# Token rows loaded ready-made, projection weights in three loads, constants issued by ScalarE, ones products in two waits, in a one-layer image transformer

## What was changed

- Loads: ScalarE issues the constants and the bias row, SyncE the rest, beginning with the patches of tile 0. The projection weights come in three loads with a wait each. Gain, position and shift or class token come as rows (344 KB in place of 56 KB), the output bias as rows (114 KB); GpSimd adds two of them into `pos`.
- TensorE: the products that spread token rows and output bias and the one of the projection bias are gone. The projection bias is a third row of the centring product. There are ten warm-up products rather than twelve, one product on ones after the first transposes and two more around the norm rows of tile 2.
- Order: `turned_rows(1)` comes ahead of `centre(0)`, `norm_rows(1)` ahead of `turned_rows(2)`, the moments of tiles 1 and 2 earlier on VectorE; the values product and the query product of block and tile 0 change places.
- The scaling of tile 2's patches is split between ScalarE and GpSimd. The sums of the output bias and of the output weights pass from ScalarE to VectorE, and the largest value of the int8 weights is taken later.
- At the end the last transposed block of the attention output and the last quantised tile go through two banks in halves (the latter's second half is read by VectorE), `ff(1)` runs ahead of `qt(2)`, and `largest(2)` ahead of `row_mean_of(2)`.

```diff
--- before.py
+++ after.py
@@ -197,23 +195,23 @@
...
-    PE_ORDER = ([("proj", 0), ("proj", 1), ("proj", 2), ("ht", 0), ("k", 0), ("q", 0), ("ht", 1), ("v", 0), ("k", 1)]
+    PE_ORDER = ([("proj", 0), ("proj", 1), ("proj", 2), ("ht", 0), ("k", 0), ("v", 0), ("ht", 1), ("q", 0), ("k", 1)]
                 + [("score", 0), ("ht", 2), ("q", 1), ("k", 2), ("score", 1), ("pt", 0), ("q", 2), ("v", 1), ("pv", 0)]
...
                 + [("ot", 0), ("ot", 1), ("pt", 3), ("wo", 0), ("ot", 2), ("pv", 3), ("wo", 1), ("ot", 3), ("fq", 0)]
-                + [("wo", 2), ("qt", 0), ("fs", 0), ("qt", 1), ("ff", 0), ("qt", 2), ("ff", 1), ("ff", 2)])
+                + [("wo", 2), ("qt", 0), ("fs", 0), ("qt", 1), ("ff", 0), ("ff", 1), ("qt", 2), ("ff", 2)])
...
+    HALVES = (("ot", BLOCKS - 1), ("qt", TILES - 1))
...
-        for part in ((0, 1) if unit[0] == "pt" else (0,)):
+        for part in ((0, 1) if unit[0] == "pt" or unit in HALVES else (0,)):
@@ -235,18 +233,17 @@
...
-            sp.dma_start(consts_sb[:], consts).then_inc(s_const, 16)
-            sp.dma_start(rowv[:], row_vecs).then_inc(s_rowv, 16)
             load_columns(0)
-            for part in range(2):
-                half = KC // 2
-                sp.dma_start(wraw[:, half * part:half * (part + 1), :].rearrange("p k d -> p (k d)"),
-                             w_proj[:, half * part * D:half * (part + 1) * D]).then_inc(s_wproj[part], 16)
-            sp.dma_start(toks[:], token_source).then_inc(s_toks, 16)
+            for part in range(3):
+                third = KC // 3
+                sp.dma_start(wraw[:, third * part:third * (part + 1), :].rearrange("p k d -> p (k d)"),
+                             w_proj[:, third * part * D:third * (part + 1) * D]).then_inc(s_wproj[part], 16)
             load_columns(1)
+            sp.dma_start(tokr[:].rearrange("p a d -> p (a d)"), token_rows).then_inc(s_tokr, 16)
             load_columns(2)
             sp.dma_start(wa[:, 0:3].rearrange("p w k d -> p (w k d)"), w_attn[:, 0:3 * DC * D]).then_inc(s_wqkv, 16)
             sp.dma_start(wa[:, 3].rearrange("p k d -> p (k d)"), w_attn[:, 3 * DC * D:]).then_inc(s_wo, 16)
+            sp.dma_start(bo[:], bo_rows).then_inc(s_bo_load, 16)
             sp.dma_start(ft[:].rearrange("p k d -> p (k d)"), ffn_t).then_inc(s_ffn, 16)
             for t in range(TILES):
@@ -277,16 +274,18 @@
...
+            def last_scaled_half():
+                t, half = TILES - 1, KC // 2
                 pool.wait_ge(s_xc[t], 16)
-                pool.tensor_tensor(xg[t][:], xc[t][:], sm[:, G1:G1 + KC].unsqueeze(2).to_broadcast([P, KC, ROWS[t]]),
+                pool.tensor_tensor(xg[t][:, half:, :], xc[t][:, half:, :],
+                                   sm[:, G1 + half:G1 + KC].unsqueeze(2).to_broadcast([P, half, ROWS[t]]),
                                    ALU.mult).then_inc(s_xg[t], 1)
...
-                pool.tensor_tensor(musig[0:r, t, 1:2], above[1][0:r, t:t + 1], powers[0:r, 0:1],
-                                   ALU.pow).then_inc(s_musig, 1)
+                pool.tensor_tensor(musig[0:r, t, 1:3], above[1][0:r, t:t + 1].to_broadcast([r, 2]),
+                                   powers[0:r, 0:1].to_broadcast([r, 2]), ALU.pow).then_inc(s_musig, 1)
@@ -363,9 +362,12 @@
...
+            pool.wait_ge(s_tokr, 16)
+            pool.tensor_tensor(pos[:], tokr[:, 1, :], tokr[:, 2, :], ALU.add).then_inc(s_pos, 1)
+            deviation_of_patches(1)
             root(2, 0)
-            scaled_patches(2)
-            deviation_of_patches(1)
+            pool.wait_ge(s_h, 1)
+            last_scaled_half()
             root(3, 0)
             deviation_of_patches(2)
             root(2, 1)
@@ -383,6 +385,8 @@
...
+            act.dma_start(consts_sb[:], consts).then_inc(s_const, 16)
+            act.dma_start(sc[SC + 2:SC + 3, :], row_vecs).then_inc(s_rowv, 16)
...
+            def first_scaled_half():
+                t = TILES - 1
+                act.wait_ge(s_xc[t], 16)
+                for k in range(KC // 2):
+                    act.activation(xg[t][:, k, :], xc[t][:, k, :], ACT.Copy,
+                                   scale=sm[:, G1 + k:G1 + k + 1]).then_inc(s_xg_half, 1)
@@ -440,6 +452,10 @@
                 act.wait_ge(s_qt_mm, t + 1)
                 if t == 0:
                     act.wait_ge(s_clear, 6)
+                if ("qt", t) in HALVES:
+                    act.activation(qT[:, t, 0, 0:ROWS[t]], ps[:, bank_of["qt", t, 0], 0:ROWS[t]], ACT.Identity,
+                                   bias=minus_round[:]).then_inc(s_qt, 1)
+                    return
                 act.activation(qT[:, t, :, 0:ROWS[t]],
                                ps[:, bank_of["qt", t, 0], 0:DC * P].rearrange("p (c n) -> p c n", c=DC)
                                [:, :, 0:ROWS[t]], ACT.Identity, bias=minus_round[:]).then_inc(s_qt, 1)
@@ -493,36 +510,16 @@
                 act.activation(devm[0:r, t, :], dev[0:r, t, :], ACT.Identity,
                                bias=row_mean[0:r, t:t + 1]).then_inc(s_devm, 1)
-            def output_sums():
-                act.wait_ge(s_wo, 16)
-                for c in range(DC):
-                    act.activation(summed[:], wa[:, 3, c, :], ACT.Copy, accum_out=wsum[:, c:c + 1]).then_inc(s_wsum, 1)
-                    act.wait_ge(s_wsum, c + 1)
-            def token_evac():
-                act.wait_ge(s_spread, 1)
-                act.activation(gain[:], ps[0:MAXR, SPREAD_BANK, D:2 * D], ACT.Copy).then_inc(s_gain, 1)
-                act.activation(pos[:], ps[0:MAXR, SPREAD_BANK, 0:D], ACT.Copy).then_inc(s_pos, 1)
-            def bo_evac():
-                act.wait_ge(s_bo_mm, 1)
-                act.activation(bo[:], ps[0:MAXR, BO_BANK, 0:D], ACT.Copy, accum_out=bsum[:]).then_inc(s_bo, 1)
             musig_evac(0)
             sc_evac()
-            token_evac()
+            first_scaled_half()
             musig_evac(1)
-            bo_evac()
+            musig_evac(2)
             ht_evac(0)
-            musig_evac(2)
-            output_sums()
             k_evac(0)
+            v_evac(0)
+            ht_evac(1)
             q_evac(0)
-            ht_evac(1)
-            v_evac(0)
             k_evac(1)
             ht_evac(2)
@@ -601,60 +600,48 @@
                         pe.matmul(ps[:, bank_of[key], 0:P], ones[:], ones[:], start=True, stop=True)
                 return bank_of[key]
-            def proj(t, part):
+            def proj(t, part, chunks=None):
...
                     bank("proj", t, 0)
-                    pe.wait_ge(s_xg[t], 1)
+                    if t < TILES - 1:
+                        pe.wait_ge(s_xg[t], 1)
                     if t == 0:
                         pe.wait_ge(s_proj_rows, 3)
-                if t == 0:
-                    pe.wait_ge(s_wproj[part], 16)
-                for k in range(part * KC // 2, (part + 1) * KC // 2):
+                if t == TILES - 1 and part == 1:
+                    pe.wait_ge(s_xg[t], 1)
+                for k in chunks or range(part * KC // 2, (part + 1) * KC // 2):
+                    if t == 0 and k % 2 == 0:
+                        pe.wait_ge(s_wproj[k // 2], 16)
+                    if t == TILES - 1 and part == 0:
+                        pe.wait_ge(s_xg_half, k + 1)
                     mm = pe.matmul(ps[0:PROJ_COLS[t], bank_of["proj", t, 0], 0:D], xg[t][:, k, :], wraw[:, k, :],
-                                   start=(t > 0 and k == 0), stop=(t == 0 and k == KC - 1))
+                                   start=(k == 0), stop=(t == 0 and k == KC - 1))
                 if t == 0 and part == 1:
                     mm.then_inc(s_proj_const, 1)
-            def projection_bias():
-                bank("proj", 0, 0)
-                pe.wait_ge(s_rowv, 16)
-                pe.wait_ge(s_sel, 1)
-                pe.matmul(ps[0:SC + 2, bank_of["proj", 0, 0], 0:D], sel[:], rowv[:, 0:D], start=True, stop=False)
+            def ones_products(n, k_bank):
+                for _ in range(n):
+                    pe.matmul(ps[:, k_bank, 0:P], ones[:], ones[:], start=True, stop=True)
...
             def turned_rows(t):
                 if t == 0:
                     pe.wait_ge(s_const, 16)
                 pe.wait_ge(s_xc[t], 16)
-                if t == 2:
-                    pe.wait_ge(s_gain, 1)
-                    pe.wait_ge(s_pos, 1)
                 for part in range(2):
                     for k in range(KC // 2):
...
-            def token_rows():
-                pe.wait_ge(s_toks, 16)
-                pe.matmul(ps[0:MAXR, SPREAD_BANK, 0:D], toks[:, D:], toks[:, 0:D], start=True, stop=True)
-                pe.matmul(ps[0:MAXR, SPREAD_BANK, D:2 * D], ones[0:1, 0:MAXR], rowv[:, D:2 * D], start=True,
-                          stop=True).then_inc(s_spread, 1)
-            def bo_rows():
-                pe.matmul(ps[0:MAXR, BO_BANK, 0:D], ones[0:1, 0:MAXR], rowv[:, 2 * D:3 * D], start=True,
-                          stop=True).then_inc(s_bo_mm, 1)
             def norm_rows(t):
```

(140 more changed lines are left out.)

8 lines of the change are left out of this document (1 added, 7 removed).

## The computation

```python
patches = x.reshape(b, C, h, P, w, P).transpose(0, 2, 4, 3, 5, 1).reshape(b, h * w, P * P * C)
z = _layernorm(patches, ln1_g, ln1_b)
z = jnp.einsum('bnp,pe->bne', z, W_proj) + b_proj          # 768 -> 256
z = _layernorm(z, ln2_g, ln2_b)
h = jnp.concatenate([cls, z], axis=1) + pos_emb            # 37 tokens
# attention: 16 heads of 16, causal, scores minus the distance of the tokens
h = h + softmax(Q @ K.T / 4 + decay) @ V @ Wo.T + bo       # Q, K, V from layernorm(h)
# int8 product: rows of layernorm(h) and the columns of rhs are scaled by absmax / 127 and rounded
h = h + (round(lhs / lhs_scale) @ round(rhs / rhs_scale)) * lhs_scale * rhs_scale
```

## Where the time went without the edit

| measure | value |
|---|---|
| device time, median of 3 | 57.97 us (57.8 to 58.05) |
| profiled execution, its own time | 57.82 us |
| its span (slowest core, core 4) | 56.2 us; the cores lie between 55.0 and 56.2 |
| mean granted TensorE clock of that core | 0.993 |
| busy: PE, PEld, DVE, ACT, POOL | 47.1, 36.9, 31.6, 25.9, 30.8 us |
| chain that ended last | PE 38%, DVE 24%, issue 15%, DMA 11% |

### Its profile

One profiled execution on the slowest core, in us unless ns is written; L12 is line 12 of the kernel. 1 busy time (PEld: TensorE's weight loads), 2 busy tenths in 40 slices (PEclk: granted clock), 3 DMA queues, 4 the chain that ended last, 5 costly groups with the idle time before them and its releaser, 6 DMA issues.

```text
span 56.2 us, 1775 instructions; the slowest of 8 cores (55.0 to 56.2 us)
## 1 busy us (share of the span) xinstructions
PE 47.1 (84%) x560; PEld 36.9 (66%) x560; DVE 31.6 (56%) x95; ACT 25.9 (46%) x75; POOL 30.8 (55%) x61
## 2 busy tenths in 40 slices
PE   0999379999999989999997989999999997964200
PEld 0998327548874646788696789798899784822100
DVE  1150392066995886777784560293854189766620
ACT  2600000034003137097869978267579954595200
POOL 3997935500982143340899488788890024267600
PEclk9999999999999999999999999999999999999997
DMA  0288989988800000000000000000000000000042
GB/s 0 70 83 251 206 241 271 284 252 243 313 35 0 17 0 0 0 0 0 0 0 12 12 0 0 12 0 0 0 12 0 0 0 0 12 6 0 23 120 79
DMA packets 1711, 3.59 MB, mean 64 GB/s; under 512 B 206, under 2 KB 805, under 8 KB 1702
## 3 DMA queue, kind: packets, MB, share of 16 engines
q1 hardware_dynamic: 1702, 3.47, 23.4%
HBM read 3.16 MB, written 0.31 MB: 62 GB/s over the span
## 4 chain that ended last, share of the span: by engine, by line
PE 38%; DVE 24%; issue 15%; DMA 11%; POOL 2%; SPq 2%; DVEq 2%; ACT 1%; POOLq 0%; ACTq 0%
DMA wraw<-w_proj 11%; PE ps L748 6%; PE ps L715 5%; PE ps L704 5%; PE ps L614 5%; DVE st L871 5%; PE ps L763 4%; DVE h L920 3%; DVE mv L877 3%; PE ps L736 2%; DVE st L863 2%; POOL rstd L326 2%; PE ps L784 2%; PE ps L729 2%; DVE zscale L985 2%
## 5 line engine op out<-in xcount | busy, mean ns | idle before, releaser
L326 POOL TENSOR_TENSOR rstd<-above,powers 111x1 f32<-111x1 f32 (+1 forms) x9 | 5.0, 556 | 10.1 <-DVE above L886 9.7
L614 PE MATMUL ps<-wraw,xg 128*111 128x256 f32 (+1 forms) x36 | 8.7, 385 | 0.4 <-DMA wraw<-w_proj 0.4
L614 PEld LDWEIGHTS ps<-wraw,xg 128*111 128x111 f32 (+1 forms) x36 | 5.9, 172 | 2.6 <-issue 1.3
L395 ACT ACTIVATE musig_t<-ps 2x111 f32<-2x111 f32 (+1 forms) x3 | 0.7, 246 | 13.2 <-PE ps L657 13.1
L704 PE MATMUL ps<-hT,wa 128*128 128x111 f32 (+1 forms) x48 | 6.2, 278 | 0.2 <-ACT KK L411 0.2
L704 PEld LDWEIGHTS ps<-hT,wa 128*128 128x128 f32 x48 | 5.7, 191 | 0.9 <-issue 0.9
L809 PE MATMUL ps<-ones 128*128 128x128 f32 x24 | 4.3, 356 | 1.4 <-POOL ones L347 1.4
L411 ACT ACTIVATE KK<-ps,bkm,consts_sb 128x111 f32<-128x111 f32 (+1 forms) x12 | 4.2, 435 | 2.0 <-PE ps L704 2.0
L809 PEld LDWEIGHTS ps<-ones 128*128 128x128 f32 x24 | 4.1, 269 | 1.4 <-issue 1.4
L936 DVE TENSOR_REDUCE mx<-ps 101x16 f32<-101x592 f32 x4 | 3.1, 774 | 2.4 <-PE ps L736 2.3
L715 PE MATMUL ps<-wa,hT 128*37 128x128 f32 x64 | 4.4, 278 | 0.0
(11 more groups left out here) (116 smaller groups left out, 102.6 us busy)
## 6 DMA issues: line engine op xcount, KB each, us to landing
wraw<-w_proj SPq DMA_DIRECT2D x2, 384.0 KB, 6.3
wa<-w_attn SPq DMA_DIRECT2D x1, 768.0 KB, 10.6
xc<-x_cols SPq DMA_DIRECT2D x2, 333.0 KB, 8.1
wa<-w_attn SPq DMA_DIRECT2D x1, 256.0 KB, 10.5
ft<-ffn_t SPq DMA_DIRECT2D x1, 256.0 KB, 10.3
out<-res SPq DMA_DIRECT2D x2, 112.0 KB, 1.9
xc<-x_cols SPq DMA_DIRECT2D x1, 222.0 KB, 4.6
consts_sb<-consts SPq DMA_DIRECT2D x1, 93.0 KB, 2.3
```

The costliest lines, as they stand in the source:

```text
L326: ins = pool.tensor_tensor(rstd[n][0:r, t:t + 1], above[n][0:r, t:t + 1], powers[0:r, 1:2], ALU.pow)
L614: mm = pe.matmul(ps[0:PROJ_COLS[t], bank_of["proj", t, 0], 0:D], xg[t][:, k, :], wraw[:, k, :], start=(t > 0 and k == 0), stop=(t == 0 and ...
```

## On the chip

Change in run time: -2.8%.

The changed kernel took 56.36 us (median of 10 runs, 56.22 to 56.67) beside 58.02 us (57.8 to 58.21, 10 runs) of the kernel before: a ratio of 0.9721 with a 95% interval of 0.9699 to 0.9744. The forecast was 56.2 us. Ratios are formed over all fast runs of both kernels, leaving out the few runs in the chip's slower state, and so can differ slightly from the quotient of two medians. The profiled execution took 56.29 us, its slowest core (core 6) had a span of 54.8 us against 56.2, and all cores lie between 54.2 and 54.8 us.

A forecast was written before the change was run, and what follows sets the result against it. The prediction took the start as bound by loads, then by TensorE, with VectorE just in time. Gains of 1.0 (start), 0.9 (TensorE) and 0.3 (end) less 0.4 us stall made 1.8 us: 56.2 us, range 55.3 to 57.2.

The forecast's parts named there:

- The start, forecast at 1.0 us: Kernel start: weights issued after two fewer loads, first wait for a third of them, not half; 1.0 us gain.
- The removed TensorE products, forecast at 0.9 us: TensorE: two token row spreads and the output bias spread go, two ones products come; 1.2 us net, 0.9 counted.
- follow: VectorE, taking its moments in an order with fewer waits, should keep up with TensorE's removed work; no separate gain.
- What is given back: Before the second scores: VectorE's weight sum, ahead of the first row maximum, and bias sum stall; 0.4 us charged.
- The end, forecast at 0.3 us: Kernel end: last quantised tile's 0.45 us copy split over two engines, largest value before row mean; 0.3 us gain.

## Review

### Why the prediction was right in its number and not in its account

**The main cause.** The gain hangs on one moved line in TensorE's order. The changed kernel issues the transposes of tile 1's patches ahead of the centring product of tile 0, and no longer behind it. With this line alone moved back and everything else of the change kept, the kernel took 57.81 us beside 57.88 us of the kernel before (ratio 0.9996, 0.9957 to 1.0035), where the changed kernel has 0.9721 (0.9699 to 0.9744). VectorE can't take tile 1's moments before the transposes, and a chain of VectorE and GpSimd work follows: from VectorE's first moments of tile 1 to its third norm of tile 0 it is 6.85 to 6.87 us in the changed kernel, in the one with the line moved back, and in two with stand-ins for removed products in either order. In all four the end of the span comes 43.7 to 43.8 us after the start of the transposes.

The traces show how the delay reaches the end when the line is moved back. TensorE idles 0.84 us for ScalarE's copies, which the transposes had filled, and the projection of tile 1 starts 0.73 us later. VectorE, which now takes tile 1's moments ahead of tile 0's second ones, idles 1.87 us for the transposes, and so TensorE later waits 0.37 us for VectorE's third norm of tile 0; it reaches that point 1.33 us later in all (20.52 against 19.19 us). In the changed kernel that norm is ready at 18.92 us, 0.27 us before TensorE takes it up: there the chain that ended last is TensorE's own work, with 69% of the span. So the two chains are there nearly of one length, and that VectorE's is the one that sets the end of the changed kernel is not shown. Nor is what the line alone would give with VectorE's old order, in which tile 0's second moments come first: all kernels with the transposes moved or moved back had the new order of VectorE.

**The account of the profile.** On the slowest core the transposes begin at 10.97 us instead of 12.72, 1.75 us earlier: 0.38 us since the projection of tile 0 starts earlier, and 1.37 us since less stands between it and them (2.95 us instead of 4.32; with the one line moved back it is 4.42). The end of the kernel gives 0.3 us more. Between, 0.65 us are given back, and the span falls by 1.75 + 0.3 - 0.65 = 1.4 us, from 56.2 to 54.8.

**The start, forecast at 1.0 us, was worth 0.4.** This term was sized wrongly. The start of the change (loads in thirds, constants and bias row issued by ScalarE) put alone into the kernel before gave 0.4 us (ratio 0.993, 0.9896 to 0.9965). On the slowest core the projection moved only from 8.40 to 8.02 us. Constants issued beside the other loads landed after 3.73 us, against 2.3 us when they were first in the one queue. On four of the eight cores VectorE's small operations on them then ran into GpSimd's clears and ended only at some 7.55 us, on a fifth at 6.90. Taking the clears off GpSimd freed them, but the time fell by no more than its uncertainty (0.9689, 0.965 to 0.9729, against 0.9721), as four cores then waited 0.2 to 0.7 us for the last third of the weights, and the patches of tile 1 landed only at 10.1 to 10.6 us. Issuing the constants first from SyncE again, in the changed kernel, gave nothing either (0.9732, 0.9696 to 0.9769): tile 1's patches then landed at up to 11.04 us.

**The removed TensorE products, forecast at 0.9 us, were the step that failed.** The forecast took TensorE's 14.85 busy us of 15.25 as a bound, so that a removed product would give back its time. (Three products of 0.68 us less two of 0.35 us are 1.3 us; it wrote 1.2 and counted 0.9.) With the transposes moved back behind the centring product, the changed kernel with stand-ins for the two token row products and the one without them both had a span of 56.2 us (57.74 us, ratio 0.9951, 0.9927 to 0.9974, and 57.81 us, ratio 0.9996, 0.9957 to 1.0035): the products stood in TensorE's wait for ScalarE's copies, which is 0.84 us long without them, and the second ran beside the centring product. A one-row stand-in for the product of the output bias, which also ran beside a centring product, cost nothing either, 1.74 against 1.73 us over its stretch. Only ahead of the moved transposes did the two cost something: with them there and the one-row stand-in further on, the kernel took 57.51 us (ratio 0.9926, 0.9886 to 0.9965), 1.2 us more than without. The stand-ins bring back the products and not ScalarE's copies of their results, whose worth was not tried. A busy share of 97% was no proof of a bound. The changed kernel shows the same share, 14.78 of 15.25 us, and two of its products there are on ones and feed nothing.

**The order of TensorE and VectorE was not priced.** The forecast let VectorE "follow". With the transposes behind the centring product TensorE waits for the chain through VectorE and GpSimd, and taking the moved transposes back cost 1.6 us by the ratios (0.9996 less 0.9721, of 58 us) and 1.4 us of span.

**What is given back was forecast at 0.4 us, and is 0.65.** The forecast put it in front of the second scores, on VectorE's sums of the output weights and the output bias. The 0.65 us is the remainder of the account above; two stretches of the traces make it up. From the start of tile 1's transposes to the third norm of tile 2, VectorE's chain takes 15.14 us (10.97 to 26.11) instead of 14.83 (12.72 to 27.55): 0.3 us. From that norm to the transposes of its result it is 0.94 us (26.11 to 27.05) instead of 0.56 (27.55 to 28.11): 0.4 us. There TensorE is late, as it waits 0.39 us for ScalarE, which now copies the values of block 0 before it copies tile 1's transposed rows. The timeline of the changed kernel:

```profile
24.00 0.79 ACT L434 ACTIVATE V<-ps 37x256 f32<-37x256 f32 x2
24.81 0.36 ACT L414 ACTIVATE hT<-ps 128x222 f32<-128x222 f32 x1
...
25.32 1.11 PE L687 MATMUL ps<-hT,wa 128*128 128x111 f32 x8 [0.39 <-ACT hT L414]
```

The weight sum itself is nearly free: from those transposes to the second scores it is 2.58 us in the changed kernel, with the sum on VectorE, and 2.53 in the kernel before, without it. That undoing the order of the copies would bring the 0.4 us back was not tried.

**The end, forecast at 0.3 us, was right**, by mechanism and size. The changed kernel with its end as before had 0.3 us more from tile 1's transposes to the end; by time it took 56.76 us (ratio 0.9816, 0.9759 to 0.9873). Its trace shows both reasons of the forecast, each at some 0.2 us: VectorE rounds the last tile 0.22 us later, counted from tile 1's transposes (38.51 us against 38.29), with the row mean ahead of the largest value, and from there to the last int8 products it is 1.58 us against 1.38, with the copy in one piece. The parts of the end were not tried one by one.

That the sum came out was luck: a start taken too large and a gain from removed products that did not exist (1.0 and 0.9 us) stood for two others (0.38 and 1.37 us) of nearly the same total.

### What to carry to other kernels

When two engines both look full, find the event after which the rest is of fixed length: compare cores and variants, and see which start leaves the same remainder. Then check which engine waits on the way, since two chains can be of nearly the same length. A product in a stream that waits for another engine's copy can be free to keep, and work that feeds a longer chain belongs ahead of the work whose inputs are still on their way. Before a gain at the start is counted in full, look for the load that lands next.

### What the runs showed of the hardware

VectorE's copy of six columns stood for 2.59 us, and a pair of products of two columns with a scalar for 2.53 us, while GpSimd cleared two tiles, against 0.17 us and 0.35 us without that. The product of two tiles was not hindered by a clear that was under way. Core 0 of the changed kernel:

```profile
4.91 0.61 DVE L892 TENSOR_TENSOR xg<-xc,consts_sb 128x444 f32<-128x444 f32 x1
...
5.01 1.81 POOL L355 MEMSET probs<- 128x2048 f32 x1
```

In the kernel before, the same operation of core 0 took 0.62 us at 5.43 us, in the middle of the same clear (5.01 to 6.82 us). The Trainium skill, page "SBUF — State Buffer", section "Who interferes with whom", says that copies and operations of one tile with scalars can take the port pair that VectorE shares with GpSimd, and that the one that comes second blocks fully, while an operation with two inputs in SBUF meets only GpSimd's reads. By that rule the small operations block and the product of two tiles does not, and the trace agrees on both counts; which of the two came first it does not settle, with the delayed copy recorded from 4.96 us and the clear from 5.00.

Two products in different rows of TensorE's array ran together without the kernel setting anything for it. In the kernel with two stand-ins and the transposes moved back, the one-row stand-in (row 0) and the three-row centring product (rows 96 to 98) ran in 0.61 us from 11.93 to 12.54 us, where the centring product by itself takes 0.62. The Trainium skill, page "TensorEngine Tiling (Array Packing)", section "Key Properties", states that different tiles of the array can load weights and multiply in parallel; the trace agrees.

The six transposes of tile 0 took 0.82 us on cores 2 and 7 of the changed kernel and 1.49 us on cores 0 and 1, with a granted clock of 1.00 in all of these stretches. What makes the difference is open.
